# Attention of a fused layer: two f32 products as three split products each, tokens streamed from DRAM, replicated indices in half rows

## The chip, the cores and the metric

One NeuronCore of a Trainium2 chip runs the whole program. The metric is device time in microseconds (us) of one execution. Engines are named as the profile names them: PE (TensorE matmuls), PEld (its weight loads), DVE (VectorE), ACT (ScalarE), POOL (GpSimd), SP (SyncE, which here only issues DMAs).

## The reference, cut to what matters

The layer is a cross attention, a feed-forward layer with looked-up weights, a graph attention and a mixture of experts, one after the other. The change touches the first attention alone:

```python
q_hk = (hidden_q @ Wq.T).reshape(Bv, Sv, H, K)                 # 16 heads, 4 x 512 tokens, 512 -> 128
q_big = jnp.einsum('bshk,hkq->bshq', q_hk, w_kc_q)             # 128 -> 384
q_big = _apply_rope(q_big, sin_q[None, :, None, :], cos_q[None, :, None, :])
q_r = jnp.einsum('bshq,hqr->bhsr', q_big, W_qr)
k_r = jnp.einsum('bld,hdr->bhlr', kv_r, W_kr)
attn = jax.nn.softmax(jnp.einsum('bhsr,bhlr->bhsl', q_r, k_r), axis=-1)
ctx_c = jnp.einsum('bhsl,bld->bhsd', attn, kv_r)
ctx_lat = jnp.einsum('bhsd,hkd->bhsk', ctx_c, w_kc_kv)
return ctx @ Wo.T
```

## The kernel before, in words

`phase_prepare` normalizes the tokens, transposes them into `xT` (four k-tiles of 128 rows by 2048 tokens, f32, kept in SBUF for the whole attention), folds the weights of each head into `w1` (query) and `w2` (output) and stores both to DRAM, and stores the raw affinities `aff` of the later graph attention. It goes in four groups of four heads and four token tiles. In a group, ACT copies for each head a `w1`, a `w2` and an `affo` tile out of PSUM and then copies four transposed token tiles. `affo` has two buffers: the copy of head h waits until the store of head h-2 has landed (`s_affo`, line 322). SP issues a group's four `aff` stores and then its `w1` and `w2` stores (lines 234 to 240). The phase ends when all stores have landed.

`phase_attention` works in 64 units, unit u = 4h + b being head h and sequence b. All engines run the same body per head, the first and the last head written out and 14 in a loop. Inside a body each engine has a fixed order by hand, with semaphores between the engines.

PE in unit u (`body`): `turn` (16 transposes of the previous unit's probabilities), `look_up` (33 small matmuls on one-hot indices, a background task), `context` of unit u-1, `query` of u (line 716, three f32 matmuls), `output` of u-1 (two of four), `scores` 0 and 1 of u, `q_heads` of u+1 (line 682, four f32 matmuls), `scores` 2, then `latent` of u+1, `scores` 3 and the rest of `output` mixed. A matmul in f32 appears in the trace as two records. `latent`, `scores` and `output` are already split products (`split_product`, lines 119 to 123): both factors are cut into a high and a low part in fp32r, and high by high, low by high and high by low are summed in PSUM.

ACT in unit u: the head's weight cuts `high_part` (b = 1 and 3), `evac_back` (four copies of the transposed probabilities), `evac_lut`, `evac_ctx` of u-1 (two copies), `evac_qp`, the exponentials 0 and 1, `evac_q` of u+1, the exponentials 2 and 3. DVE: a background task (top-k), `spread` (line 889, one-hot of the replicated indices), the low part of `qp`, maxima, the low part of `qT`, rotary products, additions to the output. POOL: `low_part` of weights, `lut_add`, `ctx_low`, the rotary sums `ab_add` and `c_add` (lines 510 and 515).

SP feeds all this (`weights`, line 483 on): per head `wq`, `wc`, `w1`, `w2`, an index tile, an affinity tile, and per unit `replicate` (line 467): eight DMAs, each a row of 8448 bytes from DRAM broadcast to 16 partitions of `idxr`. `replicate` for unit u+2 waits until `spread` of u+1 has read `idxr`. `wc` and `w2` pass through one buffer `part_raw`.

Of the kernel before, what the change touches and what calls it, by code (L numbers as in the profile page):

```python
# [53 lines left out]
HALF_BLOCKS = (BLOCKS + 1) // 2  # L54
TOP = int(SEQ * 0.3)
# [18 lines left out]
def stand(eng):  # L74


    eng.nop(nofuse=True)
# [66 lines left out]
def phase_prepare(nc, a, x_sb, xT, kvT, kv, ident, g):  # L144


    with ExitStack() as stack:
        sb, banks, sem = scoped(nc, stack)
        GROUP = HEADS // BATCH
        assert HEADS == TILES  # L150
        ctxT = sb("ctxT", [P, T])
# [24 lines left out]
        flat = xT[:, :, :].rearrange("p k t -> p (k t)")  # L176
# [31 lines left out]
        s_lut = sem("s_lut")  # L208
        s_idx0h = sem("s_idx0h")
# [3 lines left out]
        def _(sp):  # L213
# [31 lines left out]
            sp.wait_ge(s_fout, 32 * BATCH + 16)  # L245

# [13 lines left out]
        def _(pe):  # L260
# [10 lines left out]
            for n in range(BATCH):  # L271
# [27 lines left out]
        def _(act):  # L299
# [13 lines left out]
            for n in range(BATCH):  # L313
# [10 lines left out]
                for t in range(n * SEQ_T, (n + 1) * SEQ_T):  # L324
                    act.wait_ge(s_tr, t + 1)
                    act.activation(xT[:, :, t * P:(t + 1) * P],
# [4 lines left out]
        def _(dve):  # L331
# [24 lines left out]
            ch = Chain(dve, s_ch)  # L356
            for b in range(BATCH):
# [7 lines left out]
                for t in range(lo, lo + SEQ_T):  # L365
                    if t >= 4:
                        dve.wait_ge(s_tr, t - 3)
                    dve.tensor_scalar(xn[:, t % 4, :], x_sb[:, t, :], mv[:, t, 0:1], rstd[:, t:t + 1],
                                      ALU.subtract, ALU.mult).then_inc(s_xn, 1)

# [15 lines left out]
def phase_attention(nc, a, x_sb, xT, kvT, kv, ident, g):  # L386

    with ExitStack() as stack:
        sb, banks, sem = scoped(nc, stack)
        rot = sb("rot", [P, 2 * QT, SEQ])  # L390
        wq = sb("wq", [P, KT, HK])
        part_raw = sb("part_raw", [P, DIM])
        wc = sb("wc", [P, 2, 4 * P], F32R)
        w1 = sb("w1", [P, D_CQ])
# [3 lines left out]
        qrot = sb("qrot", [P, QT, SEQ])  # L398
        qp = sb("qp", [P, 2, SEQ], F32R)
        attn = sb("attn", [P, 2, SEQ_T, SEQ])  # L400
# [26 lines left out]
        names = """rot_in  # L427
            wq_in wc_in w1_in w2_in aff_in idx_in
# [5 lines left out]
            wc_hi wc_lo w2_hi w2_lo q_lo qp_lo ctx_lo""".split()  # L434
# [16 lines left out]
        def _(sp):  # L451
# [4 lines left out]
            wq_f = wq[:, :, :].rearrange("p k n -> p (k n)")  # L456

            def replicate(h, b):
# [11 lines left out]
            def weights(h):  # L470

                need(sp, s["q_full"], h * 4)
                load(wq_f, a["wq"], h, "wq_in")
                need(sp, s["w2_hi"], h)
                need(sp, s["w2_lo"], h)
                load(part_raw[:, :], a["wc"], h, "wc_in")
                if isinstance(h, int) and h == 0:
                    sp.dma_start(rot[:, :, :], a["rot"]).then_inc(s["rot_in"], 16)
                replicate(h, 0)
                need(sp, s["qp_full"], h * 4)  # L480
                load(w1[:, :], a["w1"], h, "w1_in")
                replicate(h, 1)
                sp.wait_ge(s["wc_hi"], h + 1)
                sp.wait_ge(s["wc_lo"], h + 1)
                stand(sp)
                load(part_raw[:, :], a["w2"], h, "w2_in")

                if not (isinstance(h, int) and h == HEADS - 1):
                    need(sp, s["idx_cast"], h)
                    stand(sp)  # L490
                    load(idx[:, :], a["idx"], h + 1, "idx_in")
                need(sp, s["kept_made"], h)
                need(sp, s["tanh_done"], h)
                load(aff[:, :], a["aff"], h, "aff_in")
                for b in range(2, BATCH):
                    replicate(h, b)
# [1396 lines left out]
```

## Time and profile before

| | |
|---|---|
| median of 3 runs | 2710.62 us (2707.54 to 2713.13) |
| profiled execution | 2716.91 us, its span 2714.7 us |
| busy over the span | PE 2516.6 us (93%), DVE 2033.5 (75%), ACT 1152.9 (42%), POOL 1128.6 (42%) |
| granted PE clock, mean | 0.965 of full speed |
| DMA | 335.61 MB, mean 124 GB/s |

The prepare phase fills the first 114 us of the span, attention goes on to about 1580 us, the other phases follow. Busy shares are means over these stages. Matmul records overlap, so a group's mean duration is longer than the pace of its matmuls; the pace is read from start to start.

### The profile page before, as it was taken

The page shows a single profiled execution, that of the slowest core. Times are in us where ns is not written, and L with a number is a line of the kernel's source. Part 1 is how long each engine was busy: PE and PEld are TensorE (multiplying, and loading weights), DVE is VectorE, ACT ScalarE, POOL GpSimd, SP SyncE. Part 2 cuts the span into 40 slices and gives each one's busy share as a digit, 9 for nine tenths or more (in the row PEclk, how much of TensorE's full clock was granted, in tenths as well). Part 3 has the DMA queues.
Part 4 walks back from the last instruction along what each step waited for, and adds up shares of the span by engine and source line. Part 5 has one row for each costly group of instructions (what it writes and reads, how often), then busy time and mean ns, then how long its engine had stood idle before and what let it go on. Part 6 is the DMA issues. An engine that isn't in the chain of part 4 may idle for free. (4 is left out here: it accounts for less than half of the span.)

```text
span 2714.7 us, 45373 instructions
## 1 busy us (share of the span) xinstructions
PE 2516.6 (93%) x14424; PEld 1823.3 (67%) x14424; DVE 2033.5 (75%) x3428; ACT 1152.9 (42%) x2091; POOL 1128.6 (42%) x1001
## 2 busy tenths in 40 slices
PE   3789999999999999999999979999965999999997
PEld 1346565556555555555556668877855999999997
DVE  4268888888888888888888834576557888888885
ACT  2433343333333333333334333333313666666664
POOL 0023333333333333333333334433514777777774
PEclk7889999999999999999999989999977999999999
DMA  8635443544344434443444140101106999999996
GB/s 262 210 62 103 91 68 73 92 87 83 62 88 86 90 60 83 86 90 60 83 94 87 21 173 0 47 0 46 47 31 215 265 271 268 267 268 269 267 268 119
DMA packets 151958, 335.61 MB, mean 124 GB/s; under 512 B 42640, under 2 KB 62480, under 8 KB 143120
## 3 DMA queue, kind: packets, MB, share of 16 engines
q1 hardware_dynamic: 81056, 242.82, 36.9%
q0 software_dynamic: 28672, 67.13, 11.1%
q10 hardware_dynamic: 42096, 24.25, 3.2%
q8 instruction: 40, 0.66, 0.1%
q14 instruction: 94, 0.77, 0.1%
HBM read 262.41 MB, written 71.70 MB: 123 GB/s over the span
## 5 line engine op out<-in xcount | busy, mean ns | idle before, releaser
L510 POOL TENSOR_TENSOR qrot<-prod 128x512 f32<-128x512 f32 x128 | 162.1, 1290 | 770.3 <-DVE prod L824 770.3
L588 ACT ACTIVATE attn<-ps_s,nmax 128x512 f32<-128x512 f32 x256 | 174.9, 685 | 375.9 <-DVE nmax L840 375.9
L1570 POOL DMA_INDIRECT out<-y_e,rows x128 | 223.8, 1748 | 88.9 <-issue 38.4
L682 PE MATMUL ps_q<-xT,wq 128*128 128x512 f32 x512 | 237.2, 607 | 9.2 <-DMA wq<-in_wq 9.2
L755 PE MATMUL ps_t<-attnT,kv 128*128 128x512 f32 x512 | 236.8, 605 | 0.7 <-ACT attnT L597 0.7
L870 DVE MAX8 top<-left 128x8 f32<-128x512 f32 x304 | 210.2, 691 | 19.8
L872 DVE MATCH_REPLACE8 left<-top,left 128x512 f32<-128x512 f32 x288 | 194.7, 676 | 0.0
L1559 POOL DMA_INDIRECT xg<-via_xn,rows x128 | 145.7, 1139 | 88.0 <-PE ps_xg L1613 48.3
L840 DVE TENSOR_REDUCE nmax<-ps_s 128x1 f32<-128x512 f32 x256 | 172.8, 684 | 9.0 <-PE ps_s L123 3.1
L716 PE MATMUL ps_q<-qrot,w 128*128 128x512 f32 x384 | 177.5, 599 | 0.0
L682 PEld LDWEIGHTS ps_q<-xT,wq 128*128 128x128 f32 x512 | 100.0, 196 | 111.2 <-issue 96.2
L824 DVE TENSOR_TENSOR prod<-ps_r,rot 128x512 f32<-128x512 f32 x256 | 164.2, 684 | 0.0
L119 PE MATMUL ps_s<-kvT,qp 128*128 128x512 f32 x256 | 132.6, 518 | 32.4 <-DVE qp L899 31.4
L597 ACT ACTIVATE attnT<-ps_t 128x512 f32<-128x512 f32 x256 | 132.1, 601 | 64.8 <-PE ps_t L737 63.9
L755 PEld LDWEIGHTS ps_t<-attnT,kv 128*128 128x128 f32 x512 | 92.0, 189 | 94.0 <-issue 91.8
L850 DVE SCALAR_TENSOR_TENSOR x_sb<-ps_t,rsum,x_sb 128x512 f32<-128x512 f32 x192 | 141.3, 736 | 11.6 <-issue 10.6
L119 PE MATMUL ps_tgu<-xgT,cut_g 128*128 128x256 f32 x512 | 145.4, 284 | 1.4 <-ACT xgT L1668 1.4
L123 PE MATMUL ps_tgu<-xgT,cut_g 128*128 128x256 f32 x512 | 145.2, 284 | 0.3 <-DVE xgT L1747 0.3
L120 PE MATMUL ps_tgu<-xgT,cut_g 128*128 128x256 f32 x512 | 144.6, 282 | 0.0
L119 PE MATMUL ps_tgu<-xgT,cut_u 128*128 128x256 f32 x512 | 143.9, 281 | 0.0
L120 PE MATMUL ps_tgu<-xgT,cut_u 128*128 128x256 f32 x512 | 143.9, 281 | 0.0
L123 PE MATMUL ps_tgu<-xgT,cut_u 128*128 128x256 f32 x512 | 143.6, 280 | 0.0
(233 smaller groups left out, 6869.7 us busy)
## 6 DMA issues: line engine op xcount, KB each, us to landing
idxr<-via_idxh SPq DMA_DIRECT2D x512, 132.0 KB, 5.2
raw_g<-in_w_gate SPq DMA_DIRECT2D x64, 512.0 KB, 6.1
raw_u<-in_w_up SPq DMA_DIRECT2D x64, 512.0 KB, 7.8
raw_d<-in_w_down SPq DMA_DIRECT2D x64, 512.0 KB, 5.7
idx<-in_idx SPq DMA_DIRECT2D x16, 528.0 KB, 7.4
via_lutgu<-w_gu ACTq DMA_DIRECT2D x16, 352.0 KB, 4.4
fold<-in_woT ACTq DMA_DIRECT2D x4, 1024.0 KB, 21.1
x_sb<-in_x SPq DMA_DIRECT2D x4, 1024.0 KB, 19.3
```

Source lines behind the costliest of these rows:

```text
L119: pe.matmul(out, a_hi, b_hi, start=start, stop=False)
L120: pe.matmul(out, a_lo, b_hi, start=False, stop=False)
L123: return pe.matmul(out, a_hi, b_lo, start=False, stop=stop)
L588: act.activation(attn[:, b % 2, j, :], ps_s[j % 2][:, :], ACT.Exp, bias=nmax[:, b % 2, j:j + 1], accum_out=esum[:, b % 2, j:j + 1]).then_i ...
L682: mm = pe.matmul(ps_q[:, :], wq[:, k, :], xT[:, k, b * SEQ:(b + 1) * SEQ], start=(k == 0), stop=(k == KT - 1))
L716: mm = pe.matmul(ps_q[:, :], w1[:, t * P:(t + 1) * P], qrot[:, t, :], start=(t == 0), stop=(t == QT - 1))
L755: mm = pe.matmul(ps_t[1][:, :], kv[:, b * SEQ_T + l, :], attnT[:, l, :], start=(l == 0), stop=(l == SEQ_T - 1))
L824: ins = dve.tensor_tensor(prod[:, t, :], ps_r[r][:, :], rot[:, tab, :], ALU.mult)
L840: dve.tensor_reduce(nmax[:, b % 2, j:j + 1], ps_s[j % 2][:, :], AX, ALU.max, negate=True)\
L870: dve.max(top8[:, :], src[:, :]).then_inc(s["topk"], 1)
L872: dve.match_replace(left[:, :], top8[:, :], src[:, :], LOWEST).then_inc(s["topk"], 1)
L1570: pool.indirect_dma_start(a["acc"][:, :], bass.IndirectOffsetOnAxis(ap=rows[:, qq, n:n + 1], axis=0), y[:, qq % 2, n, :], None, compute_op ...
```

## The change

In attention, `q_heads` and `query` become split products: 12 and 9 fp32r matmuls of 512 columns in place of 4 and 3 in f32. For that, `wq` and `w1` are cut per head (ACT high part, POOL low part), the rotated query `qrot` is cut per unit into `qcut` (three ACT copies, three POOL subtractions), and the tokens come cut from the prepare phase (a DVE subtraction per tile, `low_x`). High and low tokens don't stay in SBUF: prepare stores them (2 MB per sequence, `via_xs`), and SP loads 2 MB per unit into one buffer `xs`, as soon as `q_heads` of the unit before is done. Weights pass through two raw buffers, `wc` and `w2` through a, `wq` and `w1` through b. `attn` has one buffer instead of two. `replicate` issues 16 half rows of 4224 bytes instead of 8 rows. The loads are spread over the units of a head.

```diff
 # prepare, SP, after the four aff stores of a group
+                sp.wait_ge(s_out, (n + 1) * SEQ_T)
+                sp.wait_ge(s_xlo, (n + 1) * SEQ_T)
+                sp.dma_start(a["xs"][n], xs[:, n % 2, :, :, :].rearrange("p c k t -> p (c k t)").bitcast(F32))\
+                    .then_inc(s_xs, 16)
                 heads = slice(n * GROUP, (n + 1) * GROUP)
 # prepare, PE, before the transposes of tile t
-                        pe.wait_ge(s_out, t - 1)
+                        pe.wait_ge(s_xlo, t - 1)
 # prepare, DVE
+            def low_x(t):
+                dve.wait_ge(s_out, t + 1)
...
+                dve.tensor_tensor(xs[:, half, 1, :, part], ps[6 + t % 2][:, :].rearrange("p (k c) -> p k c", k=KT),
+                                  xs[:, half, 0, :, part], ALU.subtract).then_inc(s_xlo, 1)
 # attention, SP
                 for r in range(SAME):
-                    row = a["idxh"][bass.ds(h, 1), b * SAME + r, :]
-                    sp.dma_start(idxr[r * LUT:(r + 1) * LUT, :], row.broadcast_to([LUT, BLOCKS * P]))\
-                        .then_inc(s["idx_rep"], 16)
+                    for c in range(PIECES):
+                        part = slice(c * BLOCKS * P // PIECES, (c + 1) * BLOCKS * P // PIECES)
+                        row = a["idxh"][bass.ds(h, 1), b * SAME + r, part]
+                        sp.dma_start(idxr[r * LUT:(r + 1) * LUT, part], row.broadcast_to([LUT, BLOCKS * P // PIECES]))\
+                            .then_inc(s["idx_rep"], 16)
+            def tokens(u, b):
+                need(sp, s["q_full"], u)
+                for c in range(4):
+                    part = slice(c * 2 * SEQ, (c + 1) * 2 * SEQ)
+                    sp.dma_start(xs_flat[:, part], a["xs"][b][:, part])\
+                        .then_inc(s["xs_in"], 16)
...
             def body(h):
-                weights(h)
+                more = not (isinstance(h, int) and h == HEADS - 1)
+                for b in range(BATCH):
+                    u = h * 4 + b
+                    if b == 0:
+                        sp.wait_ge(s["a_lo"], h * 2 + 1)
+                        load(raw["a"][:, :], a["w2"], h, "a_in")
...
+                    if b == 1 and more:
+                        sp.wait_ge(s["b_lo"], h * 2 + 2)
+                        load(raw["b"][:, :], a["wq"], h + 1, "b_in")
+                    if b == 2 and more:
+                        sp.wait_ge(s["a_lo"], h * 2 + 2)
+                        load(raw["a"][:, :], a["wc"], h + 1, "a_in")
+                    if b < 2 or more:
+                        replicate(h + (b + 2) // BATCH, (b + 2) % BATCH)
+                    if b == 3 and more:
+                        sp.wait_ge(s["b_lo"], h * 2 + 3)
+                        load(raw["b"][:, 0:D_CQ], a["w1"], h + 1, "b_in")
+                    if b < 2 or more:
+                        tokens(u + 2, (b + 2) % BATCH)
+                    if b == 3 and more:
+                        sp.wait_ge(s["kept_made"], h + 1)
+                        sp.wait_ge(s["tanh_done"], h + 1)
+                        load(aff[:, :], a["aff"], h + 1, "aff_in")
 # attention, POOL body
                     if b == 1:
-                        low_part(w2, part_raw, "w2", h)
...
+                        low_part(w2, "a", h * 2 + 2)
+                    for t in range(QT):
+                        query_low(u, t)
+                    if not first:
+                        ctx_low(u - 1)
+                    if b == 3 and more:
+                        low_part(wq, "b", h * 2 + 3)
+                        low_part(wc, "a", h * 2 + 3)
+                        low_part(w1, "b", h * 2 + 4)
+                    if b == 1 and more:
                         cast_indices(h)
                     lut_add(h, b)
-                    if not (isinstance(h, int) and u == 0):
-                        ctx_low(u - 1)
 # attention, ACT
+            def high_part(w, m, n, last_read, times):
+                act.wait_ge(s[m + "_in"], n * 16)
+                need(act, s[last_read], times)
+                act.activation(w[:, 0, :], raw[m][:, 0:w.shape[2]], ACT.Copy).then_inc(s[m + "_hi"], 1)
...
                     if b == 1:
-                        high_part(w2, part_raw, "w2", h, "o_full", h * 16)
-                    if b == 3 and not last:
-                        high_part(wc, part_raw, "wc", h + 1, "cc_full", h * 8 + 8)
+                        high_part(w2, "a", h * 2 + 2, "o_full", h * 16)
+                    if b == 3 and more:
+                        high_part(wq, "b", h * 2 + 3, "q_full", h * 4 + 4)
+                        high_part(wc, "a", h * 2 + 3, "cc_full", h * 8 + 8)
+                    query_high(u, 0)
                     if not first:
                         evac_back(u - 1)
+                    query_high(u, 1)
                     evac_lut(u)
+                    query_high(u, 2)
                     if not first:
                         evac_ctx(u - 1)
                     evac_qp(u)
+                    if b == 3 and more:
+                        high_part(w1, "b", h * 2 + 4, "qp_full", h * 4 + 4)
                     exps(u, b, (0, 1))
 # attention, PE
+                pe.wait_ge(s["xs_in"], u * 64 + 64)
+                need(pe, s["qp_lo"], u)
+                for part, other in ((0, 0), (0, 1), (1, 0)):
...
+                    for k in range(KT):
+                        mm = pe.matmul(ps_q[:, :], wq[:, part, k * HK:(k + 1) * HK], xs[:, other, k, :],
+                                       start=(part == other == k == 0), stop=(part == 1 and k == KT - 1))
...
+                for part, other in ((0, 0), (1, 0), (0, 1)):
+                    for t in range(QT):
+                        if part == other == 0:
+                            pe.wait_ge(s["qr_hi"], u * QT + t + 1)
+                        if other == 1:
+                            pe.wait_ge(s["qr_lo"], u * QT + t + 1)
+                        mm = pe.matmul(ps_q[:, :], w1[:, part, t * P:(t + 1) * P], qcut[:, other, t, :],
+                                       start=(part == other == t == 0), stop=(other == 1 and t == QT - 1))
```

## Rows read from the trace of the kernel before

**Rows 1.** Stretches view: stretch, length, PE, PEld, DVE, ACT, POOL busy, clock, DMA share.
```profile
200.00:1000.00 800.00, 782.07 (x3843) 473.71 (x3842) 665.73 (x1185) 311.53 (x675) 267.29 (x279) 1.00 0.45 81
```
**Rows 2.** Timeline of PE, one unit from 812.00: start, duration, line, tiles, records.
```profile
812.00 2.00 PE L737 MATMUL ps_t<-ident,attn 128*128 128x128 f32 x16
...
818.28 2.74 PE L716 MATMUL ps_q<-qrot,w 128*128 128x512 f32 x6
820.97 0.50 PE L119 MATMUL ps_t<-w,ctx 128*128 128x512 f32 x1
...
824.00 3.60 PE L682 MATMUL ps_q<-xT,wq 128*128 128x512 f32 x8
...
827.66 0.39 PE L120 MATMUL ps_s<-kvT,qp 128*128 128x512 f32 x1
...
828.36 0.50 PE L119 MATMUL ps_r<-qT,wc 128*128 128x512 f32 x1
...
830.11 0.39 PE L119 MATMUL ps_s<-kvT,qp 128*128 128x512 f32 x1
...
832.60 0.39 PE L123 MATMUL ps_q<-w,ctx 128*128 128x512 f32 x1
...
833.74 2.09 PE L737 MATMUL ps_t<-ident,attn 128*128 128x128 f32 x16
```
**Rows 3.** Timeline of POOL in the same unit.
```profile
813.79 1.28 POOL L515 TENSOR_TENSOR qrot<-prod 128x512 f32<-128x512 f32 x1 [0.65 <-DVE prod L834]
...
819.65 1.26 POOL L547 TENSOR_TENSOR ctx<-ctx_raw,ctx 128x512 fp32r<-128x512 f32 x1 [2.16 <-ACT ctx L605]
```
**Rows 4.** Timeline of ACT in the same unit; in brackets the idle time before and its end.
```profile
818.98 0.59 ACT L605 ACTIVATE ctx<-ps_t 128x512 fp32r<-128x512 f32 x1
...
824.35 0.69 ACT L588 ACTIVATE attn<-ps_s,nmax 128x512 f32<-128x512 f32 x1 [2.69 <-DVE nmax L840]
```
**Rows 5.** Timeline of DVE in the same unit.
```profile
818.40 1.31 DVE L889 TENSOR_SCALAR onehot<-idxr,g_which 128x4224 bf16<-128x4224 bf16 x1
821.69 0.69 DVE L899 TENSOR_TENSOR qp<-ps_q,qp 128x512 fp32r<-128x512 f32 x1 [1.98 <-ACT qp L581]
```
**Rows 6.** Timeline of SP's queue, one round of replicated indices and the load behind it.
```profile
305.96 3.81 SPq L467 DMA_DIRECT2D idxr<-via_idxh  x8
309.99 0.35 SPq L453 DMA_DIRECT2D part_raw<-via_w  x1
```
**Rows 7.** DMA issues view, whole span: count, KB each, median us from issue to landing.
```profile
via_w<-fold SPq DMA_DIRECT2D x4, 1024.0 KB, 6.3
...
via_w<-fold SPq DMA_DIRECT2D x4, 768.0 KB, 3.9
w<-via_w SPq DMA_DIRECT2D x16, 192.0 KB, 2.9
```
**Rows 8.** Timeline of PE after attention, one long gap.
```profile
1892.99 1.97 PE L1057 MATMUL ps_gu<-ident,xn 128*128 128x128 f32 x8 [5.11 <-DVE h L1443]
```
**Rows 9.** Stretches view of the clock after that gap; columns as in the first group.
```profile
1890.80:1897.60 6.80, 4.61 (x15) 4.03 (x16) 4.93 (x10) 2.62 (x5) 0.00 (x0) 0.50 0.00 0
```
**Rows 10.** Timeline of ACT in prepare.
```profile
65.31 1.08 ACT L326 ACTIVATE xT<-prep 128x512 f32<-128x512 f32 x2
...
75.53 0.60 ACT L323 ACTIVATE affo<-prep 128x512 f32<-128x512 f32 x1 [0.17 <-PE prep L286]
```
**Rows 11.** Timeline of SP's queue in prepare and at the start of attention.
```profile
70.60 8.66 SPq L236 DMA_DIRECT2D via_aff<-affo  x4
...
106.28 0.43 SPq L239 DMA_DIRECT2D via_w<-fold  x1
...
114.20 0.35 SPq L453 DMA_DIRECT2D wq<-in_wq  x1
```
**Rows 12.** DMA issues view, 70 to 71 us: the store of head 4's affinities.
```profile
via_aff<-affo SPq DMA_DIRECT2D x1, 256.0 KB, 4.1
```
**Rows 13.** Timeline of DVE where its loop jumps back.
```profile
323.62 0.70 DVE L870 MAX8 top<-affin 128x8 f32<-128x512 f32 x1 [4.07 <-issue]
```

More of the change, by code:

```diff
@@ L369, in _ @@
                                       ALU.subtract, ALU.mult).then_inc(s_xn, 1)
+                    if t % SEQ_T > 0:
+                        low_x(t - 1)
+                low_x(b * SEQ_T + SEQ_T - 1)
             dve.wait_ge(s_tanh, 2)
@@ L398, in phase_attention @@
         qrot = sb("qrot", [P, QT, SEQ])
+        qcut = sb("qcut", [P, 2, QT, SEQ], F32R)
         qp = sb("qp", [P, 2, SEQ], F32R)
[L400 removed]
+        attn = sb("attn", [P, SEQ_T, SEQ])
         attnT = sb("attnT", [P, SEQ_T, SEQ])
@@ new lines, in tokens @@
+            def tokens(u, b):
[4 more added lines that the diff above has]
+                        .then_inc(s["xs_in"], 16)
+            load(raw["b"][:, :], a["wq"], 0, "b_in")
+            tokens(0, 0)
+            load(raw["a"][:, :], a["wc"], 0, "a_in")
+            sp.dma_start(rot[:, :, :], a["rot"]).then_inc(s["rot_in"], 16)
@@ L678, in q_heads @@
                 if b == 0:
-                    pe.wait_ge(s["wq_in"], h * 16 + 16)
-                need(pe, s["qp_evac"], u)
-                for k in range(KT):
-                    mm = pe.matmul(ps_q[:, :], wq[:, k, :], xT[:, k, b * SEQ:(b + 1) * SEQ],
-                                   start=(k == 0), stop=(k == KT - 1))
+                    pe.wait_ge(s["b_hi"], h * 2 + 1)
+                pe.wait_ge(s["xs_in"], u * 64 + 64)
+                need(pe, s["qp_lo"], u)
+                for part, other in ((0, 0), (0, 1), (1, 0)):
+                    if part == 1 and b == 0:
+                        pe.wait_ge(s["b_lo"], h * 2 + 1)
+                    for k in range(KT):
+                        mm = pe.matmul(ps_q[:, :], wq[:, part, k * HK:(k + 1) * HK], xs[:, other, k, :],
+                                       start=(part == other == k == 0), stop=(part == 1 and k == KT - 1))
                 mm.then_inc(s["q_full"], 1)
@@ L708, in query @@
                 if b == 0:
-                    pe.wait_ge(s["w1_in"], h * 16 + 16)
+                    pe.wait_ge(s["b_lo"], h * 2 + 2)
                 need(pe, s["o_add"], u * 4 - 4)
-                for t in range(QT):
-                    if t < 2:
-                        pe.wait_ge(s["ab_add"], u * 2 + t + 1)
-                    else:
-                        pe.wait_ge(s["c_add"], u + 1)
-                    mm = pe.matmul(ps_q[:, :], w1[:, t * P:(t + 1) * P], qrot[:, t, :],
-                                   start=(t == 0), stop=(t == QT - 1))
+                for part, other in ((0, 0), (1, 0), (0, 1)):
[6 more added lines that the diff above has]
+                                       start=(part == other == t == 0), stop=(other == 1 and t == QT - 1))
                 mm.then_inc(s["qp_full"], 1)
@@ L736, in turn @@
                 for l in range(SEQ_T):
-                    tr = pe.transpose(ps_t[j % 3][:, l * P:(l + 1) * P], attn[:, b % 2, j, l * P:(l + 1) * P],
+                    tr = pe.transpose(ps_t[j % 3][:, l * P:(l + 1) * P], attn[:, j, l * P:(l + 1) * P],
                                       ident[:, :])
```

136 lines of the change are left out of this document (74 added, 62 removed).

## The prediction

> **What bounds the kernel now.** I read the stretches view first: in 200 to 1000 us PE is busy 782 of 800 us at a granted clock of 1.00, DVE 666, ACT 312, POOL 267 [rows 1]. Attention is bound by PE, so I read PE's timeline of one unit next and count from its first transpose, 812.00, as +0. The next unit begins at 833.74, so a unit takes 21.74 us [rows 2]. Then I read the same 22 us of ACT, POOL and DVE for who comes last at each meeting point. One such point matters: PE's `output` begins at 820.97, behind `query`, and `ctx_low` on POOL ends at 819.65 + 1.26 = 820.91 [rows 2, 3]. So `query` (818.28 to 820.97) just covers the chain from `context` over two ACT copies and one POOL subtraction. Last comes SP's queue, as the change lays 2 MB more per unit on it.
>
> **What PE saves.** Pace, start to start: from 830.11 to 832.60 lie 11 fp32r matmuls, 2.49 us, so 0.226 each. `q_heads` runs from 824.00 to the `scores` matmul one pace ahead of 827.66, 3.43 us, `query` 2.69 us [rows 2]. As 12 and 9 matmuls they take 2.72 and 2.04, a saving of 0.71 and 0.65 us per unit. The first is on PE's path and counts. The second uncovers the POOL chain: `query` would end at +8.3, `ctx_low` still ends at +8.9 [rows 2, 3], so PE waits and I count nothing (bounds 0 and 0.65). In units b = 1 POOL's order puts the `w2` subtraction ahead of three `query_low` and `ctx_low`. After `c_add` at 813.79 + 1.28 = +3.07, five subtractions of 1.27 us [rows 3] end at +9.4 instead of +8.9: PE waits 0.5 us more, 16 times, 8 us (bounds 0 and 24, if POOL slows beside the one-hot operation).
>
> **What the added copies cost.** Three ACT copies of 0.6 us per unit [rows 4] fall where ACT waits: the first can start when `ab_add` is done, near +0, as the first `evac_back` is due at +0.6; the others stand before waits for PE. ACT and POOL stay far from full: 312 + 37 units x 1.8 = 379 and 267 + 37 x 3.8 = 408 of 800 us [rows 1, 3]. Nothing, bounds 0 and 0.1 us per unit. One buffer for `attn` costs nothing: PE has turned unit u-1 before it makes the scores of u, and the exponentials wait for those anyway.
>
> **The new wait: `w1` in front of the exponentials.** In units b = 3 SP issues `w1` of the next head behind `replicate`, and ACT waits for it between `evac_qp` and the exponentials. `replicate` may start when `spread` has read `idxr`: 818.40 + 1.31 = +7.7 [rows 5]. Eight issues and the next load's start take 309.99 - 305.96 = 4.03 us, 0.504 per issue [rows 6]. With 0.25 us for the wait, sixteen take from +7.95 to +16.0; only then is `w1` issued, and it lands 2.9 us later [rows 7], +18.9. ACT was due at the exponentials at 824.35 = +12.35 [rows 4]. Behind it on ACT stand exponentials 0 and 1 and `evac_q`; PE's `scores` 2 waits for the first, `latent` for the last, DVE for both. From +18.95: `w1` copy 0.5, two exponentials 0.69 each [rows 4], `evac_q` 0.6, a hop: `latent` begins at +21.45 instead of 828.36 = +16.36 [rows 2], 5.1 us late, with the saving of `q_heads` swallowed. PE stands about 5 us in one piece. After a gap of 5.11 us later in the trace [rows 8] the granted clock is 0.50, the 1.2 GHz level, up to 1897.60 [rows 9], so 4.6 us of PE time ran at half speed, 2.3 us lost; I take 1.8 here (bounds 0 and 2.5). Together 6.9 us, 15 times (no next head behind the last): 103 us, bounds 70 and 125.
>
> **Tokens.** `tokens` for u+2 can be issued at about +16 to +18, behind `replicate`. At 6.3 - 3.9 + 0.5 = 2.9 us per MB in the queue (the `w2` store, issued 0.5 us behind the `w1` store [rows 7]) 2 MB are in by about +26, that is +5 of the next unit; `q_heads` needs them at +12. Covered by 7 us, nothing; without that cover each microsecond late is one per unit, 64 us. Broadcast halves are the unknown here: by bytes each takes half of a row, then issuing bounds them.
>
> **Prepare.** The low part needs ACT's copy (1.08 us for two [rows 10]), a DVE subtraction of 0.69 [rows 5] and, for the third and fourth tile of a group, PE's wait on it: about 0.8 us for each, 1.6 per group, 6 us. Heavier is SP's order: `xs` (2 MB) goes out behind the last `low_x`, ahead of `w1`, `w2` and the next group's affinities. Head 4's affinities, issued at 70.60 [rows 11], now take 4.1 us, as `w1` and `w2` are ahead [rows 12], and land at 74.7; ACT's copy into the same buffer (head 6) is due at 75.53 [rows 10]. In the new order `xs` leaves at about 70.3, and until head 4's tile is in pass 1.7 us to the first data, 6 us for 2 MB, 2.2 and 2.9 for `w1` and `w2`, 0.7 for the tile: 83.8, while the copy is due at 75.53 + 1.6 = 77.1. ACT stands 6.7 us, and as PE runs on to the end of the group some 5.7 of it remain; three times, 17 us. At the end 106.28 to 114.20 [rows 11] grows by the `xs` store (6) and the later issue (3 beyond the 1.6): 9 us. Sum 32, bounds 18 (half of the waits absorbed) and 45 (16 KB rows slower, clock drops). The start of attention moves both ways (tokens before the first matmul, affinities earlier): 0, bounds -4 and +6.
>
> **Sum.** `q_heads` 49 x -0.71 = -35; b = 1 +8; `w1` +103; prepare +32: +108 us. On the profiled execution's 2716.91 that is 2825; that execution lies 6 us over the median of 2710.62, so about 2820.
>
> **Rivals.** (1) *The loads are early enough and the saving shows*, faster: for b = 3 `w1` would have to land by +12.35, issued by +9.4 after three of the sixteen transfers, and in prepare the tile by 77.1. Then -0.71 x 64 = -45, +8, prepare at most its 18: about 2690. For it: only two waits stand against 45 us. Against: the issue pace and the order of the stores [rows 6, 11]. 0.08. (2) *Only prepare shows*, ACT's wait being hidden by something that I don't see on PE: -45 + 8 + 32, about 2705. 0.08. (3) *The DMA queue becomes the bound*: if a broadcast transfer costs about 1 us whatever its size (no row shows a half one), 16 of them, 2 MB and the weights take over 25 us per unit: 64 x 3.5 more, about 3000. 0.05. (4) *ACT's loop outgrows its instruction store.* DVE stands 4.07 us for issue where its loop jumps back [rows 13]; In ACT's timeline I found no such gap, but its body grows by 14 copies and their waits. If it began to stall so, some 3 us on PE at 14 jumps give 2860. 0.07. The Trainium skill ("Runtime: NRT & Kernel Launch", section "Instruction fetch mechanics") says that most engines hold two blocks of 256 instructions and that a taken branch stalls where its target lies outside them. By that rule ACT's body stays inside and only SP's longer loop, which has time there, would stall; the trace agrees as far as DVE's gap goes.
>
> **How the numbers follow.** My forecast, 2820, has 0.72; its own range is 2755 (bounds 18 and 70, part of the saving of `query`) to 2865 (45 and 125). With rival 4 inside, 2750 to 2880 leaves out rivals 1 to 3, 0.21. A measurement of this kernel tells 0.2% (5 us) from no change. Slower: 0.72 + 0.05 + 0.07 = 0.84. Faster: rival 1 and half of 2, 0.12. Same: 0.04.
>
> **What would show it.** In the new profile: `ps_q` matmuls at a pace of 0.23 us; POOL's `ctx` subtraction ending `output`'s wait in every unit; ACT idle for some 9 us before the `w1` copy of each b = 3, released by a DMA, with a unit near 28.5 us there and 21.1 elsewhere; a clock of 0.5 behind it; attention beginning near 146 us instead of 114; ACT in prepare waiting for `via_aff`. I am wrong if `w1` lands before ACT comes to it, if PE keeps all four units of a head alike, or if PE waits for `xs` in attention.

## The result and the profile after

| | before | after |
|---|---|---|
| median | 2711.34 us (2707.54 to 2713.13, 4 runs) | 2811.74 us (2808.94 to 2815.37, 4 runs) |
| ratio after / before, 95% interval | | 1.0373 [1.0355, 1.0391] |
| profiled execution, its span | 2716.91, 2714.7 us | 2812.88, 2811.1 us |
| packets of instruction fetches on the page's queue q14 | 94 | 33 |

The change costs 100 us; the profiled spans differ by 96.4. First the stretches view of after, 200 to 1000 us, which answers to [rows 1]:

```profile
200.00:1000.00 800.00, 720.26 (x3912) 513.86 (x3911) 647.80 (x1135) 354.71 (x760) 411.42 (x386) 0.97 0.55 166
```

PE is busy 720 of 800 us instead of 782, at 0.97 instead of 1.00. It has less to do and stands longer. The waits view of after (engine, line, what it waited for: us in total, times, longest) says where:

```profile
ACT w L699 <- DMA raw_b<-via_w: 151.4, 16, 11.3
...
POOL w L591 <- ACT w L699: 114.9, 15, 7.9
...
PE ps_s L120 <- ACT attn L653: 76.0, 16, 5.2
...
PE ps_t L120 <- POOL ctx L603: 38.7, 64, 2.5
...
PE ps_q L768 <- DMA xs<-via_xs: 24.5, 2, 23.0
...
ACT affo L332 <- DMA via_aff<-affo: 12.3, 3, 4.5
...
PE ps_q L802 <- POOL qcut L598: 11.7, 16, 0.8
```

The first three are one chain: `w1` comes from DRAM, ACT waits for it, PE waits for the exponentials behind it. Here it is in one unit b = 3 of after, counted from the unit's first transpose at 518.64. The timeline of SP's queue:

```profile
526.73 7.82 SPq L493 DMA_DIRECT2D idxr<-via_idxh  x16
534.87 0.35 SPq L479 DMA_DIRECT2D raw_b<-via_w  x1
```

The timeline of ACT (in brackets the idle time before, and its end):

```profile
527.80 0.60 ACT L646 ACTIVATE qp<-ps_q 128x512 fp32r<-128x512 f32 x1 [0.99 <-PE ps_q L802]
537.66 0.52 ACT L699 ACTIVATE w<-raw_b 128x384 fp32r<-128x384 f32 x1 [9.26 <-DMA raw_b<-via_w]
538.09 0.67 ACT L653 ACTIVATE attn<-ps_s,nmax 128x512 f32<-128x512 f32 x1
```

The timeline of PE, answering to [rows 2]:

```profile
518.64 1.47 PE L823 MATMUL ps_t<-ident,attn 128*128 128x128 f32 x12
520.62 0.63 PE L823 MATMUL ps_t<-ident,attn 128*128 128x128 f32 x4 [0.51 <-ACT attnT L662]
...
525.12 2.64 PE L802 MATMUL ps_q<-qcut,w 128*128 128x512 f32 x9
528.22 0.50 PE L120 MATMUL ps_t<-w,ctx 128*128 128x512 f32 x1 [0.46 <-POOL ctx L603]
...
531.08 2.88 PE L768 MATMUL ps_q<-xs,wq 128*128 128x512 f32 x12
538.90 0.79 PE L120 MATMUL ps_s<-kvT,qp 128*128 128x512 f32 x1 [4.94 <-ACT attn L653]
...
540.35 0.63 PE L120 MATMUL ps_r<-qT,wc 128*128 128x512 f32 x1
...
546.20 1.47 PE L823 MATMUL ps_t<-ident,attn 128*128 128x128 f32 x12
```

And the stretches view for what follows the gap:

```profile
538.90:542.00 3.10, 3.10 (x7) 2.43 (x8) 1.42 (x3) 1.74 (x5) 1.83 (x4) 0.50 0.94 341
```

SP issues `w1` at +16.2, it lands at +19.0, `latent` begins at +21.7 and the unit takes 27.56 us. Behind the gap PE runs 3.1 us at a granted clock of 0.50, the 1.2 GHz level, so 1.5 us are lost to the clock.

To see all units, take from ACT's timeline the start of each copy into `ctx_raw` (one per unit). The distances between them, summed by the position b in the head from which they run, in us of the profiled spans (from the last copy to the end of the span it is 1138 to 1144 us in every kernel here):

| kernel | start to first copy | b = 0 (15) | b = 1 (16) | b = 2 (16) | b = 3 (16) |
|---|---|---|---|---|---|
| before | 172.3 | 355.0 | 347.8 | 349.1 | 346.3 |
| after | 201.3 | 315.7 | 367.7 | 347.1 | 437.7 |
| difference | +29.0 | -39.3 | +19.9 | -2.0 | +91.4 |
| e4_dve_ops (before, loop moved) | 171.7 | 326.3 | 347.9 | 349.1 | 348.0 |
| e1_w1_late | 199.3 | 342.6 | 361.0 | 346.8 | 354.3 |
| e8_aff_first | 201.1 | 320.8 | 372.2 | 347.0 | 356.7 |
| e9_onehot_later | 201.9 | 331.3 | 353.4 | 362.6 | 434.0 |
| e2_affo4 | 196.0 | 315.7 | 365.9 | 346.9 | 437.1 |
| e3_whole_rows | 200.2 | 315.8 | 363.1 | 347.3 | 433.1 |
| e15_stall_back | 200.2 | 332.2 | 360.7 | 347.1 | 437.4 |
| e10_qheads_only | 191.1 | 317.8 | 339.3 | 340.0 | 351.9 |
| e12_cuts_behind_qp | 185.1 | 317.7 | 339.2 | 338.8 | 350.3 |
| e13_interleaved | 176.7 | 317.8 | 339.2 | 338.9 | 350.8 |
| e16_qT_before_kept | 176.4 | 317.7 | 339.3 | 339.2 | 346.4 |

Two entries of the difference were not in the forecast: b = 0 gains 39 us where q_heads alone explains 15 x 0.71 = 11, and b = 1 loses 20. For b = 1, POOL's timeline in one such unit (476.55 to 482.49) and in the unit b = 2 behind it (500.53):

```profile
476.55 1.27 POOL L591 TENSOR_TENSOR w<-raw_a,w 128x512 fp32r<-128x512 f32 x1
477.78 4.75 POOL L598 TENSOR_TENSOR qcut<-qrot,qcut 128x512 fp32r<-128x512 f32 x3
482.49 1.26 POOL L603 TENSOR_TENSOR ctx<-ctx_raw,ctx 128x512 fp32r<-128x512 f32 x1
...
500.53 3.73 POOL L598 TENSOR_TENSOR qcut<-qrot,qcut 128x512 fp32r<-128x512 f32 x3
```

DVE's timeline in the unit b = 1, and then PE's:

```profile
479.91 1.49 DVE L974 TENSOR_SCALAR onehot<-idxr,g_which 128x4224 bf16<-128x4224 bf16 x1
```
```profile
482.58 0.50 PE L802 MATMUL ps_q<-qcut,w 128*128 128x512 f32 x1 [0.76 <-POOL qcut L598]
483.90 0.62 PE L120 MATMUL ps_t<-w,ctx 128*128 128x512 f32 x1 [0.82 <-POOL ctx L603]
```

Where the one-hot operation falls among POOL's three subtractions, these take 1.0 us more and the operation 1.49 us instead of 1.31 [rows 5]; PE stands twice, and behind the second wait its matmuls take about 0.62 instead of 0.39 us, at the lower clock.

In prepare the lines are these; ACT's timeline first, then PE's (eight transposes at half speed behind a wait), then SP's queue, which answers to [rows 10, 11]:

```profile
85.10 0.60 ACT L332 ACTIVATE affo<-prep 128x512 f32<-128x512 f32 x1 [4.53 <-DMA via_aff<-affo]
```
```profile
88.87 2.17 PE L303 MATMUL prep<-ident,xn 128*128 128x128 f32 x8 [4.51 <-DVE xn L389]
```
```profile
72.18 0.33 SPq L243 DMA_DIRECT2D via_xs<-xs  x1
...
133.17 0.43 SPq L247 DMA_DIRECT2D via_w<-fold  x1
...
134.75 1.41 SPq L250 DMA_DIRECT2D via_idxh<-idx0h  x1
145.49 0.35 SPq L479 DMA_DIRECT2D raw_b<-in_wq  x1
```

Attention's first load leaves at 145.49 instead of 114.20.

### The profile page after: what moved, and what is told of

Same layout as the page of the kernel before. It is cut to its first block and busy times, and to the rows that moved or that the text cites. A ratio compares the mean times of both kernels' runs of the same rounds, so it can differ in the third digit from the quotient of the medians.

```text
span 2811.1 us, 49443 instructions
## 1 busy us (share of the span) xinstructions
PE 2475.7 (88%) x14872; PEld 1941.1 (69%) x14872; DVE 2061.6 (73%) x3444; ACT 1263.0 (45%) x2315; POOL 1412.2 (50%) x1225
## 5 line engine op out<-in xcount | busy, mean ns | idle before, releaser
L598 POOL TENSOR_TENSOR qcut<-qrot,qcut 128x512 fp32r<-128x512 f32 x192 | 255.4, 1359 | 0.0
L955 DVE MAX8 top<-left 128x8 f32<-128x512 f32 x304 | 210.2, 691 | 19.8
L768 PE MATMUL ps_q<-xs,wq 128*128 128x512 f32 x768 | 187.3, 393 | 24.5 <-DMA xs<-via_xs 24.5
L925 DVE TENSOR_REDUCE nmax<-ps_s 128x1 f32<-128x512 f32 x256 | 173.9, 686 | 21.7 <-PE ps_s L124 16.9
L802 PE MATMUL ps_q<-qcut,w 128*128 128x512 f32 x576 | 175.0, 443 | 13.0 <-POOL qcut L598 11.7
L768 PEld LDWEIGHTS ps_q<-xs,wq 128*128 128x128 f32 x768 | 145.6, 190 | 56.0 <-issue 23.4
L1644 POOL DMA_INDIRECT xg<-via_xn,rows x128 | 136.6, 1067 | 86.1 <-PE ps_xg L1698 49.1
L120 PE MATMUL ps_s<-kvT,qp 128*128 128x512 f32 x256 | 109.1, 426 | 77.4 <-ACT attn L653 76.0
L1326 POOL TENSOR_TENSOR dn<-ld,dn 128x512 fp32r<-128x512 f32 x44 | 59.8, 1360 | 200.8 <-ACT dn L1259 200.8
L802 PEld LDWEIGHTS ps_q<-qcut,w 128*128 128x128 f32 x576 | 109.3, 190 | 69.9 <-issue 30.1
L707 ACT ACTIVATE qcut<-qrot 128x512 fp32r<-128x512 f32 x192 | 124.6, 649 | 43.6 <-POOL qrot L559 43.3
```

The source lines that it names most:

```text
L120: pe.matmul(out, a_hi, b_hi, start=start, stop=False)
L598: pool.tensor_tensor(qcut[:, 1, t, :], qrot[:, t, :], qcut[:, 0, t, :], ALU.subtract)\
L768: mm = pe.matmul(ps_q[:, :], wq[:, part, k * HK:(k + 1) * HK], xs[:, other, k, :], start=(part == other == k == 0), stop=(part == 1 and k ...
L802: mm = pe.matmul(ps_q[:, :], w1[:, part, t * P:(t + 1) * P], qcut[:, other, t, :], start=(part == other == t == 0), stop=(other == 1 and t ...
L925: dve.tensor_reduce(nmax[:, b % 2, j:j + 1], ps_s[j % 2][:, :], AX, ALU.max, negate=True)\
L955: dve.max(top8[:, :], src[:, :]).then_inc(s["topk"], 1)
```

## The experiments

Each edit is made to the changed kernel where nothing else is said. Each run is compared by its ratio to runs of the kernel before on the same chip; the median of those was 2715.89 us beside e1 to e4_dve_pad, 2712.41 beside e4_dve_ops to e10, 2714.5 beside e12 to e15, 2716.2 beside e16.

### e1: w1 cut late

```diff
                     evac_qp(u)
-                    if b == 3 and more:
-                        high_part(w1, "b", h * 2 + 4, "qp_full", h * 4 + 4)
                     exps(u, b, (0, 1))
...
                     exps(u, b, (2, 3))
+                    if b == 3 and more:
+                        high_part(w1, "b", h * 2 + 4, "qp_full", h * 4 + 4)
```

POOL's cut moves behind `c_add` of the next unit in the same way.

> The changed kernel, with the two w1 copies of units b = 3 moved back: ACT's behind all four exponentials, POOL's behind c_add of the next unit. Theory (ACT stands about 10 us for w1 ahead of the exponentials, and PE behind it): the b = 3 units fall from 27.4 us to about 21.6, the rest stays as it is; 15 times 5.7 = 86 us less, so about 2725 us (2715 to 2735), and ACT's w1 copy no longer shows a wait of 10 us. Rival (the b = 3 units are long for another reason, such as the two copies of wq and wc at their start or the transfers themselves): the wait moves with the copy, PE's gap stays, the time stays within 10 us of 2812.

Measured 2748.57 us, ratio 1.0127 [1.0106, 1.0148], against 1.0373 for the changed kernel: 67 us less. The units b = 3 fall by 83.4 us, as the theory has it, and the rival (the time stays) is out. But b = 0 grows by 26.9, and so the time stays above the 2715 to 2735 expected. The waits view of DVE in e1, 300 to 1550 us, names what is late next:

```profile
DVE top L956 <- DMA affin<-via_aff: 57.2, 14, 4.7
```

The affinities of the next head are issued behind 2 MB of tokens. In after, DVE's waits view of the same stretch has no such line: there PE stood for `w1`, and this wait did not show.

### e8: affinities ahead of the tokens

This edit stands on top of that of e1.

```diff
+                    if b == 3 and more:
+                        sp.wait_ge(s["kept_made"], h + 1)
+                        sp.wait_ge(s["tanh_done"], h + 1)
+                        stand(sp)
+                        load(aff[:, :], a["aff"], h + 1, "aff_in")
                     if b < 2 or more:
                         tokens(u + 2, (b + 2) % BATCH)
-                    if b == 3 and more:
...
```

> The changed kernel with w1 cut late as in e1_w1_late, and SP issuing the affinities of the next head ahead of the 2 MB of tokens in units b = 3. Theory (in e1_w1_late the saving of 83 us in the units b = 3 was partly given back in b = 0, 27 us, since DVE waits 4.1 us in 14 heads for affinities that stand behind the tokens): the wait is gone, b = 0 falls from 22.8 us to 21.1, about 2721 us (2715 to 2728). Rival (it is the store of kept or the queue's load that makes them late, or the tokens now come late): DVE's wait stays over 2 us or PE waits for xs, 2740 to 2755.

Measured 2743.39 us, ratio 1.0106 [1.0077, 1.0135], which can't be told from e1. DVE's wait is gone from the list and b = 0 falls by 21.8 us, as expected; but b = 1 grew by 11.2, nine of its sixteen units taking 24.0 us instead of 22.4 (two in e1, six in after), and the phases behind attention, which the edit leaves alone, took 6.4 us more than in e1's profiled span. In the unit b = 1 of after shown above, one of those of 24.0 us, the clock falls behind PE's two waits for POOL. How many units do so differs from run to run, and what decides it stays open.

### e9: the one-hot operation later

This edit stands on top of that of e8.

```diff
-                    if not last:
-                        spread(u + 1)
                     low_part(qp, ps_q, "qp", u)
+                    if not last:
+                        spread(u + 1)
```

> e8_aff_first with DVE's one-hot operation moved behind the low part of qp, away from POOL's three query subtractions. Theory (in units b = 1 the one-hot operation holds POOL up: the three subtractions take 4.75 us there and 3.73 in b = 2, so ctx_low comes 1 us late and PE waits, in some heads with a fall of the clock behind it): POOL's three take 3.7 to 3.9 us in b = 1 too, those units fall from 22.4 or 24.0 us to about 21.7, 13 to 20 us less than e8_aff_first. Rival (POOL is late by its own five subtractions, whatever DVE does): the same time, or some us more where the replicated indices, asked for 2 us later, come late.

Measured 2817.52 us, ratio 1.0376 [1.0352, 1.0400]: slower by 74 us. The tile view of `qcut` on POOL over 300 to 1550 us (duration in ns, min/median/max), first of e8, then of e9:

```profile
L598 POOL TENSOR_TENSOR qcut<-qrot,qcut x168: 1259/1275/2421, 308.9 to 1535.7; 128x512 fp32r<-128x512 f32 x168
```
```profile
L598 POOL TENSOR_TENSOR qcut<-qrot,qcut x159: 1259/1272/1309, 311.4 to 1545.3; 128x512 fp32r<-128x512 f32 x159
```

So the theory's mechanism holds: away from the one-hot operation no subtraction takes over 1.31 us, and the units b = 1 take 21.8 to 22.1 us, none 24.0. In its new place the operation meets POOL's subtraction for `wc` in units b = 3, and this one now takes 2.30 to 2.33 us in all 13 heads of that stretch, instead of 1.29 to 1.31 in e8. The price of the move was missed. The other units take up to 1 us longer, as PE now waits for DVE's low part of `qT` (65.3 us in 53 waits), and since SP may ask for indices only after the one-hot operation, `w1` is issued later again: in one unit b = 3 SP issues it at 541.38, ACT makes its cut at 544.12, issues three stores behind it (until 546.85) and comes to `evac_back` of the next unit only at 547.91. PE waits for those copies up to 4.0 us (43.9 in 26 waits), runs behind this wait at a granted clock of 0.50 (550.44 to 554.00), and b = 3 is back at 27.5 us (the mean of 15). ACT's waiting for `w1` itself is short now (11.7 us in 11 waits); late is the work behind it.

### e2: four affinity buffers in prepare

```diff
+        slots = (affo[:, 0, :], affo[:, 1, :], ctxT[:, 0:SEQ], ctxT[:, SEQ:2 * SEQ])
...
-                    if h >= 2:
-                        act.wait_ge(s_affo[h % 2], 16 * (h // 2))
...
+                    if n > 0 and h % GROUP == 0:
+                        act.wait_ge(s_affo[(n - 1) % 2], 16 * GROUP * ((n - 1) // 2 + 1))
...
```

> The changed kernel with four buffers for the affinity tiles of prepare instead of two (the other two lie in ctxT, which is free by then), so that ACT need not wait for a store that stands behind the xs store. Theory (ACT's three waits of 4.5 us, 12.3 us in sum, are on the path of prepare): attention begins 10 to 14 us earlier, about 2800 us (2795 to 2803). Rival (prepare is bound by the stores themselves, 6.4 us for each 2 MB and 10.8 for each 1 MB behind it): ACT's waits vanish but the end of prepare does not move, within 3 us of 2812.

Measured 2801.53 us, ratio 1.0311 [1.0291, 1.0332]: faster than the changed kernel, 17 us by the two ratios and 6 by the nearest ends of their intervals. In its trace, SP's queue shows attention's first load:

```profile
137.85 0.35 SPq L482 DMA_DIRECT2D raw_b<-in_wq  x1
```

That is 7.6 us earlier than in after, for 12.3 us of ACT's waits taken away. In the six traces with two buffers this load leaves at 144.4 to 145.9 us; in e2, e10 and e12, which have four buffers and the same prepare, it leaves at 137.9, 138.4 and 131.2. So the waits were on the path, for some 6 to 15 us, and the larger part of the 31 by which this load came later lies elsewhere in prepare. Why e12 is 7 us ahead of the other two is open.

### e3: whole rows again

```diff
-PIECES = 2
+PIECES = 1
```

> The changed kernel with the indices replicated by 8 transfers of whole rows, as in the kernel before: SP issues w1 some 4 us earlier in units b = 3. Theory A (in the queue an 8448-byte packet took 0.904 us in the trace before, two 4224-byte packets 0.51 in the trace after; one replicate is 128 and 256 of them, so 7.2 us of the 16 engines instead of 4.1; what SP gains at the issue the data lose behind it): w1 lands 0 to 2 us earlier, 2780 to 2815 us. Theory B (the sixteen issues alone make w1 late): w1 lands 4 us earlier in 15 units, 60 us less, about 2750. A third case (the queue becomes too full for tokens as well): PE waits for xs, slower than 2830.

Measured 2804.85 us, ratio 1.0332 [1.0312, 1.0352], some 11 us less by the ratios and 1 by the nearest ends of the intervals: theory A. SP's queue in a unit b = 3 of e3, then the DMA issues view of the whole span, then ACT's timeline:

```profile
523.30 3.85 SPq L493 DMA_DIRECT2D idxr<-via_idxh  x8
527.46 0.35 SPq L479 DMA_DIRECT2D raw_b<-via_w  x1
```
```profile
idxr<-via_idxh SPq DMA_DIRECT2D x512, 132.0 KB, 5.3
...
raw_b<-via_w SPq DMA_DIRECT2D x16, 192.0 KB, 6.8
```
```profile
534.15 0.52 ACT L699 ACTIVATE w<-raw_b 128x384 fp32r<-128x384 f32 x1 [9.18 <-DMA raw_b<-via_w]
```

With eight issues `w1` leaves 4.16 us after the first of them and lands about 6.7 us later; with sixteen it left after 8.14 us (526.73 to 534.87) and landed 2.8 us later (537.66). From the first issue to ACT's copy it is 10.85 us with whole rows and 10.93 with halves. What the queue of issues gives back, the queue of data takes: in this order `w1` is late either way.

### e4 and e15: where DVE's loop lies

The first attempt (e4_dve_pad) put 16 empty instructions ahead of DVE's loop in the kernel before.

> The kernel before, with 16 empty instructions on DVE just ahead of its attention loop, about as many as the change adds to DVE in prepare; nothing else is changed. Theory (DVE's stall at the jump back of its loop, 4 us at each head before and none in the changed kernel, hangs on where the loop body lies in its instruction memory): the stall is gone in all or most heads, the instruction fetches of DVE during attention too, and the time falls by 15 to 30 us to about 2680 to 2695. Rival (the stall went because the changed kernel gives DVE slack at the jump, or because its waits fall differently): the stall stays, within 5 us of 2711.

Measured 2715.81 us, ratio 0.9996 [0.9985, 1.0008], with 94 packets on q14 as before. It says nothing: DVE has 6350 records in both traces and q14 as many packets, so nothing shows that the loop moved. The second attempt uses real operations:

```diff
+            for j in range(16):
+                dve.tensor_scalar(room[:, j:j + 1], mv[:, 0, 0:1], 1.0, None, ALU.mult)
             dve.wait_ge(s_tanh, 2)
```

> The kernel before with 16 tiny DVE operations (128x1) at the end of prepare, so that DVE's attention loop lies 16 instructions further on, as it does in the changed kernel; the 16 empty instructions of the run before this were not in the program at all. Theory (DVE's stall of 4 us at each jump back hangs on where the loop body lies in its instruction memory): no stall at the jump, DVE's instruction fetches during attention fall from 74 to about 10, the first units of the heads fall from 23.7 us to 21.7, 15 times 1.9 = 29 us less: 2684 to 2700. Rival (the changed kernel hides the stall by slack): unchanged within 5 us of 2716.

Measured 2690.02 us, ratio 0.9916 [0.9896, 0.9936]. Sixteen operations of 128x1 make the kernel before 22 us faster, with b = 0 down by 28.7 in the profiled span. e15 does the reverse on the changed kernel, with 112 of them:

> The changed kernel with 112 tiny DVE operations (128x1) at the end of prepare, so that with the 16 of the change DVE's loop lies 128 instructions further on than in the kernel before: 128 times 64 bytes is one of the fetches of 8192 bytes that the trace shows, so the body meets the borders of these fetches as it did in the kernel before. Theory (place alone decides; the changed kernel's units b = 0 of 21.05 us hold a stall that went by luck): DVE stalls at the jump again, 70 or more fetches in attention, units b = 0 of 22.5 to 23 us, 20 to 30 us more than the changed kernel: 2832 to 2842. Rival (the gap in b = 3 hides the stall): fetches come back, the time stays within 5 us of 2812.

Measured 2829.17 us, ratio 1.0428 [1.0411, 1.0446]: 15 us more than the changed kernel, less than the 20 to 30 expected: b = 0 grew by 16.5 us, not by the 28.7 that the place was worth in the kernel before. Part of the stall may lie beside PE's other waits there; that is not shown. The page's line of q14, a queue of instruction fetches (packets, MB, share), first of before, then of e4_dve_ops, then of e15:

```profile
q14 instruction: 94, 0.77, 0.1%
```
```profile
q14 instruction: 30, 0.24, 0.0%
```
```profile
q14 instruction: 99, 0.81, 0.1%
```

No row says which engines q14 serves, but e4_dve_ops moves only DVE's program. In 400 to 1400 us, inside the loops, the DMA view has 59 packets on q14 in before and 53 in e15, and none in e4_dve_ops and after. DVE's waits view, of before (whole span) and of e15 (300 to 1550 us); e4_dve_ops has no such line:

```profile
DVE top L870 <- issue: 49.6, 13, 4.3
```
```profile
DVE top L958 <- issue: 40.7, 13, 4.6
```

The same loop body, 285 instructions in the trace, stalls at one place, not 16 instructions further on, and again 128 further on. That the stall is one of place is shown for these three places. The rival, that the changed kernel only hides it, is out, since e4_dve_ops has no other change. So the changed kernel's program, lengthened by 16 subtractions `low_x`, removed a stall that has nothing to do with its purpose, worth 22 us in the kernel before (28.7 of the profiled b = 0) and 15 when it is put back.

### e10, e12, e13, e16: q_heads alone, and what it leaves

e10 takes the changed kernel back in `query`:

```diff
-        w1 = sb("w1", [P, 2, D_CQ], F32R)
-        qcut = sb("qcut", [P, 2, QT, SEQ], F32R)
+        w1 = sb("w1", [P, D_CQ])
...
-                        load(raw["b"][:, 0:D_CQ], a["w1"], h + 1, "b_in")
+                        load(w1[:, :], a["w1"], h + 1, "w1_in")
...
-                for part, other in ((0, 0), (1, 0), (0, 1)):
...
+                for t in range(QT):
...
+                    mm = pe.matmul(ps_q[:, :], w1[:, t * P:(t + 1) * P], qrot[:, t, :],
+                                   start=(t == 0), stop=(t == QT - 1))
```

with the four buffers of e2 and the order of loads of e8.

> A version meant to beat both: the changed kernel with query as in the kernel before (w1 whole in f32, no cuts of w1 and of the rotated query), four buffers for the affinity tiles, affinities ahead of tokens. The split of q_heads, the streamed tokens and the sixteen transfers stay. Theory by parts, from 2716 of the kernel before: q_heads 64 x -0.71 = -45; prepare +29 as changed, less the 11 of e2_affo4; DVE's stall -29 if it is one of place (DVE's program is as long as that of the changed kernel); ACT's wq and wc cuts at the head of b = 3 +8: about 2668 (2655 to 2690). Rival (the 0.71 us per unit is lost to the chain over ACT, POOL and DVE between the products): 2700 to 2716.

Measured 2686.72 us, ratio 0.9905 [0.9885, 0.9924], faster than before, but not to be told from before with its loop moved (0.9916). b = 0 and b = 1 fall to 21.2 us, some 0.55 below e4_dve_ops where 0.71 was expected of `q_heads`, and b = 3 stays at 22.0. Prepare still costs 19 us. Three more steps followed, each on top of the one before it. e12 moves ACT's cuts of `wq` and `wc` behind `evac_qp`:

> e10_qheads_only with ACT's cuts of wq and wc in units b = 3 moved from the head of the unit to behind evac_qp, where ACT waits for DVE anyway. Theory (at the head of the unit the two cuts hold up evac_back and with it PE's context product; the b = 3 units take 21.99 us there against 21.2 elsewhere): b = 3 falls to about 21.2, 15 times 0.8 = 12 us: about 2675 us (2668 to 2682). Rival (the cuts now hold up the exponentials, or b = 3 is long for the DMAs in it): 2684 to 2695.

Measured 2679.25 us, ratio 0.9875 [0.9859, 0.9892], inside the range expected, but its interval meets that of e10. The theory fell: b = 3 goes from 351.9 to 350.3 us only, and most of what was gained lies before attention, where nothing was changed. PE's timeline of a unit b = 3 in e12 shows another wait:

```profile
493.80 0.51 PE L124 MATMUL ps_r<-qT,wc 128*128 128x512 f32 x1 [0.69 <-DVE qT L959]
```

There DVE makes `kept` ahead of the low part of `qT`; with `q_heads` shorter, PE comes to it too early. e13 puts prepare's token tiles between the affinity tiles, on PE (shown) and on ACT, and lets DVE take the moments of the next group of tokens half a group earlier:

```diff
-                for t in range(n * SEQ_T, (n + 1) * SEQ_T):
+                    t = h
                     pe.wait_ge(s_xn, t + 1)
```

> e12_cuts_behind_qp with prepare's token tiles taken one by one behind the affinity tiles (PE and ACT), and DVE's moments of the next group taken one half group earlier. Theory (PE's four groups of 16.8 us in prepare hold about 3 us each of waits for the chain transpose, ACT copy, DVE subtraction, which then lie beside the folds): the last store is issued 8 to 12 us earlier, about 2665 us (2660 to 2670). Rival (the end of prepare is set by the stores, 8 MB more of them, and not by PE): PE is done earlier and attention begins at the same time, within 3 us of e12_cuts_behind_qp.

Measured 2665.44 us, ratio 0.9815 [0.9799, 0.9831]. SP's queue of e13:

```profile
121.09 0.35 SPq L487 DMA_DIRECT2D raw_b<-in_wq  x1
```

Attention's first load leaves 10.1 us earlier than in e12 (131.15), and the time falls: by the ratios 16 us, 8 by the nearest ends of the intervals. The chain of transpose, ACT copy and DVE subtraction was on the path of prepare; what part of the gain DVE's earlier moments have was not separated. e16 puts the low part of `qT` ahead of `kept`:

> e13_interleaved with DVE's low part of qT put ahead of the operation that makes kept, in units b = 3. Theory (in b = 3, with q_heads shorter, PE's latent waits 0.69 us for DVE's low part of qT, 10 us in sum, as it stands behind kept; ACT has had its half ready by then): the units b = 3 fall from 21.9 us to 21.3, 15 times 0.6 = 9 us less: about 2656 us (2652 to 2660). Rival (ACT's evac_q behind the two exponentials is just as late, or the b = 3 units are long for their loads): PE's wait stays or changes its releaser, within 3 us of 2665.

Measured 2665.55 us, ratio 0.9813 [0.9795, 0.9832], the same as e13. PE's waits view of e16, 300 to 1500 us:

```profile
PE ps_r L124 <- DVE qT L965: 0.7, 3, 0.2
```

The wait fell from 10.2 us in e13 to 0.7 and b = 3 by 4.4, but that is below what these runs tell apart, and the units of b = 3 scatter from 21.3 to 22.5.

e13 and e16 beat both kernels, before by 1.9%. About 0.8% of it is the place of DVE's loop; the rest, 0.9898 for e13 against e4_dve_ops, is `q_heads` less what prepare still costs: in the profiled spans of these two, b = 0 to 2 fall by 27.4 us, while the start takes 5.0 and b = 3 2.8 more.

## Why the prediction was right, and where it was not

The time came out at 2811.74 us for 2820 predicted, and slower as forecast. By position the forecast was +32, b = 0 -11, b = 1 -3, b = 2 -11, b = 3 +102; against the kernel before with its loop moved (e4_dve_ops) the changed kernel shows +29.6, -10.6, +19.8, -2.0, +89.7. Together with the 28.7 us of the loop, misses of 23 and 9 us upwards stand against 29, 12 and 2 downwards: that the sum is closer than its terms is luck. The upper end of its own range, 2865, is 10 us more than its two bounds (45 and 125) give on 2820; nothing hangs on that.

**w1 ahead of the exponentials.** Right in place and nearly in size: issue at +16.2 for +16.0, landing at +19.0 for +18.95, `latent` at +21.7 for +21.45. A unit of 27.7 us (the mean of 15) was sized 28.5: the clock's share was 1.5 us and not 1.8, and part of it already lies in the lateness of `latent`. e1 shows the cause. Rivals 1 and 2, which had `w1` early enough or the wait hidden, fall with it.

**q_heads.** Right: 12 matmuls in 2.88 us; b = 0 gives 0.70 us per unit. It does not come through in b = 2 (0.12). The failed step is "Nothing, bounds 0 and 0.1 us per unit" for ACT's copies: at the head of b = 3 (the interval of b = 2 runs into it) the first `qcut` copy stands behind the `wc` cut, which waits for PE's last `latent`, and ahead of `evac_back`, and PE waits 0.51 us for that (the row at 520.62). ACT's timeline there:

```profile
518.84 0.63 ACT L699 ACTIVATE wc<-raw_a 128x512 fp32r<-128x512 f32 x1 [0.93 <-PE ps_r L124]
519.38 0.61 ACT L707 ACTIVATE qcut<-qrot 128x512 fp32r<-128x512 f32 x1
519.90 2.04 ACT L662 ACTIVATE attnT<-ps_t 128x512 f32<-128x512 f32 x4
```

Without `qcut`, in e10, b = 2 takes 21.25 us and not 21.7; the copy by itself was not moved.

**query.** Right that its saving is not to be counted: PE waits 0.6 us for `ctx_low` in every unit (38.7 us in 64 waits).

**b = 1.** The term was mis-sized: +8 us, with 24 as the bound; without the saving of 11 it measured 31, beyond that bound. Five subtractions in a row were priced at 1.27 us each, but one that begins inside the one-hot operation takes up to 2.42. e9 shows that by moving the operation: these subtractions are free of it, and the one for `wc` takes the delay. In one unit of e9 the operation runs from 626.62 to 628.12 and that subtraction from 626.95 to 629.28, so it ends 1.16 us behind the operation, most of its usual 1.3 us. The clock behind PE's two waits, not in the sum at all, adds 1.6 us in six units. The Trainium skill ("SBUF — State Buffer", section "SBUF: two separate sides") says that a DVE operation in a two-port mode and a GpSimd operation take a shared pair of ports as an exclusive lock, and that the loser is blocked for the whole instruction. The delay measured in e9 agrees with that; whether the one-hot operation runs in such a mode no run here shows.

**Prepare.** 31 us for 32, but of other parts: ACT's waits for `via_aff` were 12.3 us for 17, and were worth 6 to 15 (e2, e10, e12). The end, from the last `w1` store to attention's first load, grew by 4.4 us (133.17 to 145.49 against 106.28 to 114.20 [rows 11]) for 9. The tile chain, priced at 6, is on the path with more: the order of e13 gave 8 at least and 16 by the ratios.

**DVE's loop.** Rival 4 looked at ACT's loop, which shows no stall: ACT's waits view of after, 300 to 1550 us, has no `issue` line. SP's loop, named beside it, has 247 records per head in after and goes on within 0.3 us of each jump. That DVE's own stall [rows 13] might go was not considered. The step that failed is an unspoken one, that a stall outside the change stays; going, it gave 28.7 us of the profiled b = 0. The Trainium skill ("Runtime: NRT & Kernel Launch", section "Instruction fetch mechanics") has a store of two pages of 256 instructions for most engines. By the sizes of that section the packets on q14, of 8.2 KB each (0.77 MB in 94), are half a page, 128 instructions, as an estimate. The stall is back when the loop lies 128 instructions further on. If the store moved on by whole pages of 256, a body of 285 could reach into a third page at only one of these two places, so both should not stall; the measurement agrees with steps of 128 instead. No other distance than 16 and 128 was run.

**Tokens.** Right but for one wait of 1.5 us: PE waits for `xs` only twice, and 23.0 of the 24.5 us lie before the first unit. From attention's first load to the first copy it is 55.8 us, and 58.1 in before, inside the -4 to +6 given for the start. The rival of a full DMA queue did not come about, at 166 instead of 81 GB/s.

## What to carry to other kernels

A load that is cut by an engine which also feeds the critical path belongs behind that engine's urgent work, and its issue must be counted with everything queued ahead of it, in issues and in data: here one copy of 0.5 us cost 6 us per head. When such a wait is removed, look at once for what it was hiding (here the affinities, then POOL beside DVE). And compare two programs only after looking at the instruction fetches of each engine: a loop's place alone was worth 0.8%.

## What was not expected of the hardware

- DVE's loop body stalls some 4 us per jump at one place in the program and not 16 instructions further on (94 and 30 packets on q14), and does again 128 further on (99).
- A POOL subtraction of 1.27 us takes up to 2.42 beside DVE's one-hot operation on 128x4224 bf16, and the operation 1.48 us (the median in after) instead of 1.31.
- Broadcast packets of 8448 bytes took 0.92 us each on average in e3, packets of 4224 bytes 0.26 in after (one in nine of these belongs to other transfers); from issue to landing it is 5.3 and 2.9 us in the DMA issues views of the two. So halving the rows made the data of one replicate some 1.7 times faster, at twice the issues.
